# A graph kernel's query pieces copied by ScalarE one to a slot over two turns, in place of three slots of one turn

### What does this kernel compute?

```python
# layer 0: x = layernorm(x + L0(x))
msg = sum_r where(rel_type == r, feat[src] @ rel_emb[r], 0) * edge_weight[:, None]
L0  = segment_sum(msg, dst, num_segments=6250)

# layer 1: x = layernorm(x + L1(x))
att = sigmoid(x[src] @ W_att[:d] + x[dst] @ W_att[d:] + b_att)
aggregated = segment_sum((x[src] @ W_msg + b_msg) * att, dst, num_segments=6250)
gi, gh = aggregated @ W_ih.T + b_ih, x @ W_hh.T + b_hh
r, z = sigmoid(i_r + h_r), sigmoid(i_z + h_z)
n = tanh(i_n + r * h_n)
h_new = (1 - z) * n + z * x
L1 = gamma * (h_new - mean(h_new)) * rsqrt(var(h_new) + eps) + beta
```

### Which lines change?

The 13 copies of a panel stood in slots 13, 14 and 15 of the turn behind the block's, five, five and three of them. Now one copy stands in each of the slots 13, 14 and 15 of that turn and in each of the slots 0 to 9 of the next. The planner lets a panel's units begin ten slots later to match, the last group of three closes one turn later, so that the last block's turn is 204 in place of 203, and two ranges of turns are longer to hold that.

```diff
--- before.py
+++ after.py
@@ -119,7 +119,7 @@
 
 def triple_turn(t):
 
-    return min(TRIPLE * t + TRIPLE, GROUPS + 1)
+    return min(TRIPLE * t + TRIPLE, GROUPS + 2)
 
 
 def block_turn(b):
@@ -134,7 +134,7 @@
 
 
 MISC = {}
-for turn in range(GROUPS + 3):
+for turn in range(GROUPS + 5):
     if turn - 1 in TURN_BLOCK:
         MISC["turned", TURN_BLOCK[turn - 1]] = len(MISC)
     if turn in TURN_TRIPLE:
@@ -158,7 +158,7 @@
 
 
     messages_at = [(block_turn(b) + 1) * SLOTS + 7 for b in range(BLOCKS)]
-    panel_at = [(block_turn(panel_block(k)) + 2) * SLOTS for k in range(PANELS)]
+    panel_at = [(block_turn(panel_block(k)) + 2) * SLOTS + 10 for k in range(PANELS)]
     done, items, units, place, item = [0] * PANELS, [], [], begin, None
     while len(units) < BLOCKS * PANELS:
         in_slot = place % SLOTS in UNIT_SLOTS if place < GROUPS * SLOTS else place % 2 == 0
@@ -455,7 +455,7 @@
                 earliest = max(earliest, units[before.unit + before.blocks - 1][0] + FACTOR_LAG + 1)
             assert earliest < units[item.unit][0] + FACTOR_LAG
             load_at.setdefault(earliest, []).append(item)
-        turns = max(max(add_at) // SLOTS + 1, GROUPS + 3)
+        turns = max(max(add_at) // SLOTS + 1, GROUPS + 5)
         hits_before = [sum(len(block_triples(n)) for n in range(b)) for b in range(BLOCKS + 1)]
 
         def pair_words(g):
@@ -756,16 +756,16 @@
                                          psum[:, SUM_BANK, 0:RELS * WINDOW].rearrange("p (r n) -> p r n", r=RELS),
                                          ACT.Copy).then_inc(sums_out, 1)
 
-                def copy_queries(k, first, end):
-                    step = MISC["queries", k]
-                    act.wait_ge(misc_made, step + 1)
-                    for i in range(first, min(end, panel_groups(k))):
-                        g = k * PANEL + i
-                        low = act.value_load(base_row[0:1, g:g + 1], min_val=max(0, STEP_NODES * g - LOW_SLACK),
-                                             max_val=min(NODES - 1, STEP_NODES * g + HIGH_SLACK))
-                        last = nc.scalar.activation(query_w[:, g * WINDOW:(g + 1) * WINDOW],
-                                                    psum[:, MISC_BANK, bass.ds(low - panel_low(k), WINDOW)], ACT.Copy)
-                    if first < panel_groups(k) <= end:
+                def copy_query(k, i):
+                    if i >= panel_groups(k):
+                        return
+                    g = k * PANEL + i
+                    act.wait_ge(misc_made, MISC["queries", k] + 1)
+                    low = act.value_load(base_row[0:1, g:g + 1], min_val=max(0, STEP_NODES * g - LOW_SLACK),
+                                         max_val=min(NODES - 1, STEP_NODES * g + HIGH_SLACK))
+                    last = nc.scalar.activation(query_w[:, g * WINDOW:(g + 1) * WINDOW],
+                                                psum[:, MISC_BANK, bass.ds(low - panel_low(k), WINDOW)], ACT.Copy)
+                    if i == panel_groups(k) - 1:
                         last.then_inc(misc_read, 1)
 
                 def sigmoid(u):
@@ -802,8 +802,10 @@
                             act.wait_ge(ln_step, 3 * b + 2)
                             nc.scalar.activation(ln[:, b % 2, 8:9], ln[:, b % 2, 7:8], ACT.Sqrt, bias=eps[:, 0:1])\
                               .then_inc(std_made, 1)
-                        if s in (13, 14, 15) and TURN_BLOCK.get(g - 1) in BLOCK_PANEL:
-                            copy_queries(BLOCK_PANEL[TURN_BLOCK[g - 1]], 5 * (s - 13), 5 * (s - 12))
+                        if s >= 13 and TURN_BLOCK.get(g - 1) in BLOCK_PANEL:
+                            copy_query(BLOCK_PANEL[TURN_BLOCK[g - 1]], s - 13)
+                        if s < 10 and TURN_BLOCK.get(g - 2) in BLOCK_PANEL:
+                            copy_query(BLOCK_PANEL[TURN_BLOCK[g - 2]], s + 3)
                         if g * SLOTS + s in unit_at:
                             sigmoid(unit_at[g * SLOTS + s])
```

### Where does the old version spend its time?

How to read it: one execution, slowest core, us unless ns; L and a number is a source line. 1 busy time by engine, 2 the same in 40 slices (tenths; PEclk the granted TensorE clock), 3 DMA queues, 4 the chain that set the end, 5 groups by cost and what they waited for, 6 DMA issues and landing times.

```text
span 2458.4 us, 41915 instructions
## 1 busy us (share of the span) xinstructions
PE 1993.2 (81%) x13511; PEld 1521.7 (62%) x13511; DVE 1928.9 (78%) x6602; ACT 1186.6 (48%) x2424; POOL 1631.7 (66%) x1621
## 2 busy tenths in 40 slices
PE   2767667677687878788798989889899898989996
PEld 2666666666566666666666666666666665645555
DVE  6866666667686878787698898989899898967766
ACT  2322323233343535354364655555565666668645
POOL 4777777777777777777777777777777777700000
PEclk9887788888898989898899999999999999999998
DMA  5534433434344444545455565655656556545401
GB/s 115 160 100 111 115 109 107 117 105 135 105 129 129 125 138 129 136 130 146 122 136 160 139 165 148 154 157 150 173 147 178 153 147 170 166 107 134 114 1 53
DMA packets 397222, 320.48 MB, mean 130 GB/s; under 512 B 233917, under 2 KB 344209, under 8 KB 396374
## 3 DMA queue, kind: packets, MB, share of 16 engines
q1 hardware_dynamic: 341526, 209.33, 30.0%
q0 software_dynamic: 51584, 105.75, 17.2%
q10 hardware_dynamic: 3892, 2.71, 0.5%
HBM read 214.17 MB, written 103.47 MB: 129 GB/s over the span
## 4 chain that ended last, share of the span: by engine, by line
POOL 35%; PE 26%; issue 14%; DVE 13%; ACT 6%; ACTq 3%; DMA 1%; POOLq 0%; DVEq 0%; SPq 0%
POOL space L672 35%; PE psum L1028 12%; PE psum L956 4%; DVE factors L1319 4%; DVE space L1299 3%; PE psum L972 2%; DVE space L1300 2%; PE psum L986 2%; ACTq L764 2%; DVE space L1292 2%; ACT factors L778 2%; PE psum L1132 1%; DVE wide L1331 1%; ACT wide L766 1%; PE psum L1069 1%
## 5 line engine op out<-in xcount | busy, mean ns | idle before, releaser
L672 POOL DMA_INDIRECT space<-in_x,index x1612 | 1630.2, 1011 | 520.1 <-issue 482.7
L1028 PE MATMUL psum<-factors,messages 128*128 128x481 f32 (+1 forms) x1568 | 775.6, 591 | 70.9 <-DVE factors L1319 66.9
L972 PEld LDWEIGHTS psum<-space 128*128 128x128 f32 x3224 | 497.4, 221 | 405.1 <-DMA space<-in_x,index 259.9
L972 PE MATMUL psum<-space 128*128 128x112 f32 (+4 forms) x3224 | 521.1, 307 | 242.8 <-DMA space<-in_x,index 236.8
L956 PEld LDWEIGHTS psum<-space 128*128 128x128 f16 x6448 | 529.9, 108 | 227.6 <-issue 153.0
L956 PE MATMUL psum<-space 128*128 128x182 f16 (+9 forms) x6448 | 606.9, 250 | 43.2 <-ACT space L747 37.5
L747 ACT ACTIVATE space<-psum 128x481 f16<-128x481 f32 (+1 forms) x808 | 414.9, 549 | 463.5 <-PE psum L956 463.5
L1299 DVE TENSOR_SCALAR space<-key_iota,words 128x686 f16<-128x686 f16 (+4 forms) x1548 | 593.2, 383 | 53.8 <-PE psum L956 52.0
L1319 DVE TENSOR_TENSOR factors<-factors,counts_in 128x481 f32<-128x481 f32 (+1 forms) x784 | 490.6, 637 | 179.9 <-ACT factors L778 178.8
L778 ACT ACTIVATE factors<-wide,messages 128x481 f32<-128x481 f32 (+1 forms) x784 | 512.0, 680 | 18.3 <-PE psum L1028 12.4
L1292 DVE TENSOR_SCALAR space<-iota,words 128x112 f32<-128x112 f32 (+4 forms) x1548 | 468.5, 354 | 56.9 <-PE psum L972 51.5
(11 more groups left out here) (152 smaller groups left out, 897.5 us busy)
## 6 DMA issues: line engine op xcount, KB each, us to landing
count_table<-space SPq DMA_DIRECT2D x202, 453.2 KB
counts_in<-count_table SPq DMA_DIRECT2D x50, 841.8 KB
space<-in_x,index POOLq DMA_INDIRECT x1612
counts_in<-count_table SPq DMA_DIRECT2D x68, 360.8 KB
counts_in<-count_table SPq DMA_DIRECT2D x20, 481.0 KB
counts_in<-count_table SPq DMA_DIRECT2D x12, 601.2 KB
counts_in<-count_table SPq DMA_DIRECT2D x5, 721.5 KB
counts_in<-count_table SPq DMA_DIRECT2D x7, 453.2 KB
```

The costliest lines, as they stand in the source:

```text
L672: pool.indirect_dma_start(out=gathered[:, s, t, :], out_offset=None, in_=x, in_offset=bass.IndirectOffsetOnAxis(ap=index[:, tile:tile + 1] ...
L972: nc.tensor.matmul(to[:, :, TILE_START[t]:TILE_START[t] + width], gathered[:, s, t, :], select[:, n % SELECT_SLOTS, 0:RELS * width].rearra ...
L1028: nc.tensor.matmul(psum[:, UNIT_BANK + item.index % 2, 0:n], messages[:, b * MSG:b * MSG + FEAT], factors[:, u % FACTORS, 0:n], start=(b = ...
```

### How long did it take before?

| | us |
|---|---|
| time before, median of 3 | 2465.73 (2465.47 to 2465.8) |
| the profiled execution's own time | 2460.15 |
| its span | 2458.4 |
| PE busy | 1993.2 (81%) |
| DVE busy | 1928.9 (78%) |
| GpSimd busy | 1631.7 (66%) |
| ACT busy | 1186.6 (48%) |

### What did the forecast say?

Until its last gather the kernel was taken as paced in turn by GpSimd and by PE, DVE and ACT work, then by compute. Late bursts 5 us plus earlier ones 3 us gave 8 us less: 2458 us, range 2449 to 2467.

### What happened to the run time?

Run time went down by 0.75%.

| | before | after |
|---|---|---|
| time, median, us | 2465.60 (2464.82 to 2465.80) | 2446.78 (2443.07 to 2451.48) |
| ratio, 95% interval | | 0.9925 (0.9906 to 0.9944) |
| profiled execution, us | 2460.15 | 2451.48 |
| span, us | 2458.4 | 2449.7 |

The two profiled executions differ by 8.7 us only: the one of before is quicker than its timed ones, the one of after is the slowest of its four. So the difference of these two traces holds less than half of the gain.

What follows compares the result with a forecast made beforehand.

Steps and rivals of the forecast that it cites:

- the change removes no copies and gives back ACT's holds: On ACT: all 202 copies stay, 0.64 us apart; the burst at 2051 us holds ACT until 2059.99 us.
- the added turn and the ten slots cost nothing: Last block one turn later, panels ten slots later: PE has a backlog to fill the added slots, so nothing counted.
- a backlog of work behind the last copies: On PE behind the last copies: many products remain, still waiting for factors for 3.30 us at 2211.56; fills added slots.
- a burst costs 3.0 us, of which 2 come back: Burst at 2051 us: 15.0 us between first count copies against 11.9 and 12.1; 2 of the 3 us return.
- two full bursts and a short one stand behind 1826 us: Behind the last long gather wait: two full bursts and the short last one, 2 x 2 + 1 = 5 us gained.
- bursts before 1826 us are absorbed by the gather slots, save where GpSimd waits, and give 3 us: Some 13 earlier bursts count only where GpSimd ran into its full four slots; 3 us gained.
- GpSimd's 37 us of waits: On GpSimd: only about 37 us of its 520.1 us idle is waiting for the others; 3 us credited from it.
- The last wait for a gather on the chain that ended last, at 1826.74 us: On the chain of waits: the last long gather wait is at 1826.74 us; from there compute sets the end.
- The rival told on the other side: Second turn: ten copies delay sigmoids and DVE's products, later panels lengthen the tail; 5 us lost, 2471 us; slower 0.10.

### Why was the prediction right in its direction and wrong in its size?

The main cause of the 18.8 us (17.6 when measured again) is that a burst of 13 copies, 0.64 us apart because each loads a register first, held ACT for about 9 us, and with it the sigmoids, the copy of the sums and the PSUM bank that DVE and PE wait for. With the register loads left out and the copies where they had been, the kernel took 2442.17 us against 2467.92, 25.8 us less: it is the length of the hold that costs. Behind the last gather PE stood idle for 5.79 us at one burst and 3.30 us at the next, and its clock fell to 1.2 GHz in each, for 6.8 us; with these bursts spread no wait there was over 0.64 us. The changed plan with the copies left in three slots gave 2464.28 us (ratio 0.9987, 0.9971 to 1.0003), so the plan is not the cause.

- That the change removes no copies and gives back ACT's holds: right. PE's wait for DVE's products fell from 66.9 to 19.0 us in the traces, where the plan alone left it at 63.5.
- That the added turn and the ten slots cost nothing: right within the scatter, by the same run of the plan alone, and by one in which only the units of panels 0 to 11 began later (2464.88 against 2462.34 us, 2.5 us more, ratio 1.0010, 0.9998 to 1.0022). But the reason given was misread: the wait of 3.30 us for factors was taken for a backlog of work behind the last copies, and it is the hold of the last burst itself, which has ACT from 2205.70 to 2210.05 us.
- That a burst costs 3.0 us, of which 2 come back: too small. It had been read between first count copies, as 15.0 us for the turn with the burst against 11.9 and 12.1 for its neighbours. But turns differ by kind with a period of three (gathered groups close in every third). Over three turns of the same kinds it is 38.9 against 33.0 us, 5.9 us, and 2.2 us of it are left after: 3.7 come back at this burst. At the one near 1920 us it is about 1, so 3.7 is no price for all of them.
- That two full bursts and a short one stand behind 1826 us: a miscount. The copies of panels 12, 13 and 14 are full bursts there, the last of them in turn 202, behind the last group; panel 15's is the short one. From the copy of the last group's sums to the end, where the bursts of panels 14 and 15 lie, the time fell from 284.8 us to 281.6 and 277.8 in the two traces of the changed kernel; the first holds 2.2 us of a slower clock near 2300 us. These two steps together made 5 us of what was measured as 10.0 (6.7 to 13.8): with only panels 12 to 15 spread, 2457.95 against 2467.92 us.
- That bursts before 1826 us are absorbed by the gather slots, save where GpSimd waits, and give 3 us: the step that failed in kind. The 3 us were a share of GpSimd's 37 us of waits. With only panels 0 to 11 spread the kernel took 2459.98 against 2467.92 us, 7.9 us less (3.2 to 12.6). Of the 37 us, 29.2 were one wait at the start, and the rest were gaps of 0.3 us as everywhere; GpSimd never waits behind the start, so nothing could come by that way. The last wait for a gather on the chain that ended last, at 1826.74 us, marks where one execution left GpSimd's pace; it doesn't say that nothing ahead of it counts. How the 7.9 us reach the end is not shown, and the cause stays open. One way is a lag of the others behind GpSimd that is carried along (9.1 us before against 5.6 after at group 162), but the one trace with only these panels spread has 5.7 us there and no gain behind its last gather (306.7 us to the end, against 305.8). Another is that the spread copies move DVE's products and with them the length of the gathers, which depends on when products begin beside them; that was not tested.

So 5 us should have been 10, and 3 us should have been 8; together they give the 18. The rival told on the other side, that ten copies in the second turn would delay DVE's products, is seen only as the 2.2 us that the burst near 2051 us still costs.

### What carries over to other kernels?

A burst of short operations on an engine that is busy for half of the span can still cost, because everything that other engines wait for stands behind it in order: put such work one piece to a slot, or shorten it, and look first at what makes it long. Read the price of a periodic event over a whole period of the schedule and count the events from the schedule, not from the turns that happen to be on the screen. Before a gain is called absorbed by a pacing engine, see whether the others really fall back to its pace before the next event, and look at what a wait begins with before it is called a backlog.

### What did the runs show of the hardware?

A register load in front of a copy on ACT costs more than the copy: 0.64 us from copy to copy with it, and with fixed columns eight copies in 0.90 us.

Gathers on GpSimd take longer when DVE's product of two SBUF operands begins beside them. Timeline of GpSimd and then of DVE, before:

```profile
1531.61 0.94 POOL L672 DMA_INDIRECT space<-in_x,index  x1 [0.30 <-issue]
1532.86 1.52 POOL L672 DMA_INDIRECT space<-in_x,index  x1 [0.30 <-issue]
1534.68 1.00 POOL L672 DMA_INDIRECT space<-in_x,index  x1 [0.31 <-issue]
```

```profile
1532.91 0.65 DVE L1319 TENSOR_TENSOR factors<-factors,counts_in 128x481 f32<-128x481 f32 x1
```

From this gather to the next it is 1.82 us, against 1.25 us from the one ahead of it. In all eight traces the 40 to 55 gathers that began within 0.15 us behind the start of such a product took 1.38 to 1.40 us on average; the 21 to 59 that began up to 0.1 us ahead of one, as here, 1.28 to 1.49 us; those with no start of one within 1 us before or behind 0.97 to 0.98 us, and 1.00 to 1.01 us where a DVE operation with one tensor input began in the 0.15 us ahead of them instead. The Trainium skill's page "GPSIMD Engine Reference", in "Specifications", says that GpSimd's SBUF interface is shared with VectorE and contended by DVE instructions with two SBUF inputs; these numbers agree. Which gathers are hit changes from one execution to the next. The time that gathers near a product took above 0.944 us each, the usual length of one, sums to 47.8 us in the trace whose last gather ends first (2144.3 us) and to 75.8 us in the one where it ends last (2166.9), and rises in nearly the same order between them; all other gathers together have 46.8 to 56.0 us of such excess, in no such order. So these meetings are most of why the gathers' end scatters.

TensorE's granted clock moves between 2.4 and 1.2 GHz all through the kernel (its mean was 0.92). Behind the last gather it fell before at both late bursts, at 2186.6 and 2210.5 us and for 6.8 us each, while PE was idle for 5.79 and 3.30 us: 16 matmuls at the lower level took 3.75 us, at the higher 1.91. With the late panels spread it didn't fall there, but in the first trace after it did near 2300 us. The stretches of 2280 to 2338 us, with the granted clock behind the busy times:

```profile
2280.00:2296.00 16.00, 14.40 (x36) 5.86 (x34) 13.44 (x23) 10.12 (x15) 0.00 (x0) 1.00 0.75 146
2296.00:2304.00 8.00, 7.10 (x27) 5.99 (x27) 4.34 (x13) 2.15 (x8) 0.00 (x0) 0.60 0.62 267
2304.00:2338.00 34.00, 33.42 (x217) 27.29 (x216) 19.57 (x65) 19.10 (x66) 0.00 (x0) 0.99 0.01 1
```

PE had been idle for 1.60 us until 2295.98, as DVE had waited for a load of counts; then the granted clock of eight microseconds was 0.60, a mean of the two levels. At the same place the second trace after had PE idle for 0.70 us and the clock stayed at 1.00. From the last product matmul to the first of the gates this execution took 41.8 us, against 39.6 in the kernel before and in the second trace after.
